# Four router steps a tile, a later rescaling of shared weights, and finishing listed apart from the gathers

### What does this kernel compute?

```python
nx = _rmsnorm(X, g2)
xf = nx.reshape(-1, d)
logits = xf @ Wr.T + expert_bias
rw = softmax(logits, axis=-1)
topw, topi = top_k(rw, 2)
topw = softmax(topw, axis=-1)
combine = sum(one_hot(topi, 8) * topw[..., None], axis=1)
shared = _swiglu(xf, sW1, sW2, sW3)            # silu(x @ w1.T) * (x @ w3.T) @ w2.T
h = silu(einsum('td,efd->etf', xf, eW1)) * einsum('td,efd->etf', xf, eW3)
eo = einsum('etf,efd->etd', h, eW2)
specialist = einsum('te,etd->td', combine, eo)
moe_out = (shared + specialist).reshape(B, S, d)
...
x = x + gb * (X + moe_out)
```

### Which lines change?

Only the order of the tail's side jobs is changed; no instruction is added or removed. The router of batch 1 is dealt in tuples of four instead of six (14 steps, 17 to 30, instead of 11), and the scatters start in step 30 instead of 28. `rescale` 2 and 3 (ScalarE copies the scaled down weights of the shared expert, VectorE forms their low part) move from steps 17 and 18 to 39 and 44. The combined list, in which `finish` of a tile stood three jobs behind its `gather`, becomes two lists: `finish` of batch 0 comes 2 steps sooner, and that of batch 1 comes 1 step sooner; the gathers of batch 1 are listed 2 steps sooner.

```diff
-def combine_jobs(b):
-    return [tuple(([("gather", b * NT + i)] if i < NT else [])
-                  + ([("finish", b * NT + i - NG + 1)] if i >= NG - 1 else [])) for i in range(NT + NG - 1)]
+def gather_jobs(b):
+    return [("gather", b * NT + i) for i in range(NT)]
+
+
+def finish_jobs(b):
+    return [("finish", b * NT + i) for i in range(NT)]
...
             (10, 1, [("rescale", 1)]),
-            (17, 1, [("rescale", 2), ("rescale", 3)]),
+            (38, 0.2, [("rescale", 2), ("rescale", 3)]),
             (20, 1, total_jobs(0)),
-            (17, 1, route_jobs(1, 6)),
-            (28, 3, scatter_jobs(1)),
+            (17, 1, route_jobs(1, 4)),
+            (30, 3, scatter_jobs(1)),
             (50, 1, total_jobs(1)),
-            (NT + NTI + 3, 0.5, combine_jobs(0)),
-            (NT + 2 * NTI + 3, 1, combine_jobs(1))]
+            (NT + NTI + 3, 0.5, gather_jobs(0)),
+            (NT + NTI + 8, 0.5, finish_jobs(0)),
+            (NT + 2 * NTI + 1, 1, gather_jobs(1)),
+            (NT + 2 * NTI + 5, 1, finish_jobs(1))]
```

### Where does the old version spend its time?

The page is one execution under the profiler, slowest core; times in us unless marked ns, Lnnn a source line. Parts: engine busy times, 40 slices in busy tenths (PEclk is TensorE's granted clock), DMA queues, the critical chain, the costliest instruction groups (busy, mean ns, idle before and its releaser), DMA issues.

```text
span 1410.5 us, 18718 instructions
## 1 busy us (share of the span) xinstructions
PE 1260.8 (89%) x5880; PEld 898.4 (64%) x5880; DVE 1087.1 (77%) x2304; ACT 876.6 (62%) x1399; POOL 412.5 (29%) x440
## 2 busy tenths in 40 slices
PE   3975768999999999999999999989988969999984
PEld 2433545666667666767756666656656858778873
DVE  4867768988988888898978887898856786557765
ACT  2645756767878667767797777667577624334431
POOL 0056421202211112211112112115731347833334
PEclk9988879999999999999999999999999989999997
DMA  5001036000000000000000002002213436634555
GB/s 202 8 1 60 1 119 239 9 5 5 8 4 9 4 5 5 8 5 9 5 5 12 20 16 81 16 5 80 89 47 117 156 108 208 200 122 149 150 146 149
DMA packets 64894, 91.23 MB, mean 65 GB/s; under 512 B 12704, under 2 KB 52705, under 8 KB 64545
## 3 DMA queue, kind: packets, MB, share of 16 engines
q1 hardware_dynamic: 45662, 55.27, 11.8%
q0 software_dynamic: 13920, 31.40, 7.7%
q10 hardware_dynamic: 5218, 3.39, 0.8%
HBM read 48.15 MB, written 41.80 MB: 64 GB/s over the span
## 4 chain that ended last, share of the span: by engine, by line
PE 66%; DVE 13%; ACT 9%; issue 6%; POOL 3%; DMA 2%; ACTq 1%; another core or an unknown queue 0%; POOLq 0%; DVEq 0%
PE PS L1977 10%; PE PS L1900 7%; PE PS L1903 7%; PE PS L1917 6%; PE PS L1920 6%; PE PS L1918 6%; PE PS L1852 6%; PE PS L2007 5%; DVE mx L1221 3%; DVE PL L1267 2%; PE PS L1838 2%; PE PS L1961 2%; PE PS L1990 2%; POOL xbuf L1640 2%; PE PS L1865 1%
## 5 line engine op out<-in xcount | busy, mean ns | idle before, releaser
L1221 DVE TENSOR_REDUCE mx<-PS 128x1 f32<-128x512 f32 x512 | 344.2, 684 | 48.0 <-PE PS L1852 45.2
L840 ACT ACTIVATE PT<-PS 128x1024 f32<-128x1024 f32 x256 | 262.3, 1025 | 188.6 <-PE PS L1903 184.8
L1267 DVE TENSOR_TENSOR PL<-PT,PH 128x512 fp32r<-128x512 f32 x512 | 361.6, 713 | 16.6 <-ACT PH L843 15.2
L843 ACT ACTIVATE PH<-PT 128x1024 fp32r<-128x1024 f32 x256 | 271.5, 1060 | 8.1
L1917 PE MATMUL PS<-PH,VH 128*65 128x512 f32 x512 | 213.2, 416 | 2.3 <-ACT OZ L854 2.3
L1920 PE MATMUL PS<-PL,VH 128*65 128x512 f32 x512 | 202.9, 396 | 0.0
L1918 PE MATMUL PS<-PH,VL 128*65 128x512 f32 x512 | 202.6, 396 | 0.0
L1852 PE MATMUL PS<-KA,Q 128*128 128x512 f32 x384 | 154.5, 412 | 13.5 <-DVE mx L1221 9.3
L1900 PE MATMUL PS<-Q,KA 128*128 128x512 f32 x384 | 129.5, 419 | 2.9 <-DMA Q<-mT 2.9
L1903 PE MATMUL PS<-Q,KB 65*128 65x512 f32 x384 | 122.3, 400 | 0.0
L1453 DVE TENSOR_TENSOR hg<-PS,sg 128x256 f32<-128x256 f32 x110 | 46.5, 423 | 79.5 <-ACT sg L945 66.2
(11 more groups left out here) (268 smaller groups left out, 2537.1 us busy)
## 6 DMA issues: line engine op xcount, KB each, us to landing
xbuf<-xT SPq DMA_DIRECT2D x26, 384.0 KB, 4.4
nxT<-in_wexp SPq DMA_DIRECT2D x9, 768.0 KB, 4.4
xg<-xbuf SPq DMA_DIRECT2D x52, 128.0 KB
ybuf<-nxT SPq DMA_DIRECT2D x44, 128.0 KB
ybuf<-yo SPq DMA_DIRECT2D x34, 128.0 KB
x<-in_x SPq DMA_DIRECT2D x8, 512.0 KB, 12.2
x_scratch<-x SPq DMA_DIRECT2D x2, 2048.0 KB, 7.3
nxT<-norm_scratch POOLq DMA_DIRECT2D x32, 128.0 KB
```

The lines of the kernel that those rows point to most:

```text
L840: act.activation(PT[:, gs % 4, :], PS[:, bk:bk + 2, :].rearrange("p a n -> p (a n)"), ACT.Exp, scale=0.125).then_inc(sem("pt"), 1)
L843: act.activation(PH[:, gs % 4, :], PT[:, gs % 4, :], ACT.Copy).then_inc(sem("pt_h"), 1)
L1221: dve.tensor_reduce(mx[:, qb % 2, i, c:c + 1], PS[:, k, :], AX, ALU.max).then_inc(sem("dve_out"), 1)
L1267: dve.tensor_tensor(PL[:, gs % 4, cols], PT[:, gs % 4, cols], phf[:, gs % 4, cols], ALU.subtract).then_inc(sem("pl"), 1)
```

### What were the times without the change?

| what | value |
|---|---|
| time, median of 3 runs | 1418.36 us (1413.89 to 1420.82) |
| the profiled execution | 1413.46 us, span 1410.5 us |
| TensorE matmul busy | 1260.8 us (89%) |
| VectorE busy | 1087.1 us (77%) |
| ScalarE busy | 876.6 us (62%) |
| GpSimd busy | 412.5 us (29%) |
| mean granted TensorE clock | 0.966 |

### What happened to the run time?

Change in run time: -0.49%.

The kernel after takes 1412.11 us (median of 12 runs, 1408.02 to 1419.67) against 1419.36 us before (12 runs, 1413.89 to 1424.92). The ratio is 0.9951 with a 95% interval of 0.9936 to 0.9967, so the change makes it about 7.0 us faster (4.7 to 9.1 us).

The account below looks back on a forecast made before the run. TensorE was taken to bound most of the tail, VectorE the router stretch. Terms of 4 and 2.5 us made 6.5 us, rounded up to 7 us for the copy; forecast 1411.0 us, range 1401.0 to 1420.0 us.

Parts of the forecast that it names:

- about one more tile before the totals end: Router stretch of the tail: about one more tile gets through before GpSimd's totals end; 2 to 5 us, say 4 us.
- three more router steps cost almost nothing behind the totals: Router stretch, after GpSimd's totals: three more router steps cost almost nothing, at 0.29 us an operation.
- the rescaling leaves the stretch, and ScalarE's copy for it gives a little more: Router stretch: the 2.82 us rescaling goes, helping one more tile through; ScalarE's copy adds a little, rounding 6.5 to 7 us.
- slots 2 us later, hidden by the lookahead of the loads: Before batch 1's loads: slots come about 2 us later, which the loads' seven steps of lookahead should hide.
- finishing one step sooner gives 2.5 us at the end: End of the tail, batch 1: the first finish one step sooner gives the fifth and last gather about 2.5 us.
- the first term: Router stretch: about one more tile through before GpSimd's totals end, with a little from ScalarE's copy, said to be 4 us.
- the second: End of the tail: finishing batch 1 one step sooner, put at about 2.5 us.

### Why was the prediction right, and which of its terms was off?

**The main cause.** The change gains because one more tile gets through VectorE while GpSimd computes the totals of batch 0 (eight operations on 128x1024 values, `total_jobs(0)`). Those totals keep GpSimd for about 23 us, and a VectorE operation with two operands in SBUF that meets one costs up to 2.9 us instead of 0.29 us. Six router operations a tile left TensorE waiting for VectorE for 10.3 us at a stretch and 2.7 us soon after; with four its waits there are 2.7, 1.2 and 5.5 us, 3.7 us less in sum. The ten tiles from the router's start (steps 17 to 27) took 44.0 us before and 40.05 us after. With the lists of gathers and finishing left as they were, and only the router dealt four operations a tile and the rescaling moved, they took 40.11 us; that kernel was 5.2 us faster (3.3 to 7.4), and the whole change 7.0 us (4.7 to 9.1). With the totals moved away and nothing else, the same ten tiles took 30.64 us and the router's comparisons 0.29 us each, which shows that the price is GpSimd's doing.

The Trainium skill says the same in "SBUF — State Buffer", section "Who interferes with whom": a VectorE instruction with two SBUF inputs contends with a GpSimd instruction that reads SBUF, and the later one is blocked until the first ends. By that rule, the trace of the kernel before agrees: a comparison that began 0.83 us into a total took 1.73 us and ended 0.16 us behind it, and the same line took 0.28 us without a total.

**Step: about one more tile before the totals end, worth 2 to 5 us, said to be 4 us.** Right. Before, step 19 ended 1.0 us behind the last total (1145.98 and 1144.94); after, step 20 ended with it (1143.98 and 1143.91). The ten tiles became 3.9 us shorter.

**Step: three more router steps cost almost nothing behind the totals.** Right: they cost nothing that shows; the four steps from 27 to 31 took 9.1 us after and 10.1 us before, and up to step 31 the gain is 4.9 us.

**Step: the rescaling leaves the stretch, and ScalarE's copy for it gives a little more.** This gave nothing that the stretch shows once the router goes by fours. The prediction counted the rescaling among the dear operations that go, and rounded its sum up from 6.5 to 7 us for the copy. With both moved and six router operations a tile, the ten tiles became 1.15 us shorter, since the next router operations were held in the rescaling's place. With four a tile and both left where they were, the ten tiles took 40.12 us; with both moved as well, 40.11 us. Whether moving them gives something elsewhere stays open: by time the fours alone are 0 to 4.5 us faster and the two together 3.3 to 7.4 us.

**Step: slots 2 us later, hidden by the lookahead of the loads.** The first scatter came 1.85 us later in the span, 2.6 us later counted from the end of step 17. The tiles that need the scattered rows show no added delay in this pair: the first five of batch 1, steps 56 to 60, took 17.28 us before and 17.24 us after. Yet from step 31 to the first gather of batch 1 the kernel after took 172.9 us and before 170.4 us. In the three kernels with later scatters it took 171.5 to 172.9 us (mean 172.3), in the three with the scatters and the totals in their old places 170.1 to 171.5 us (mean 170.7). The place of the loss differs: steps 41 to 55 took 43.9 us after (41.4 before), but 40.8 us in the kernel with the change's router part and the old lists, whose order is the same there and which lost 2.8 us in steps 56 to 65 instead. So what costs this time, which the prediction put at nothing, stays open.

**Step: finishing one step sooner gives 2.5 us at the end.** This is the term that was mis-sized. From the first gather of batch 1 to the end of the last one it took 54.5 us before and 53.0 us after, and 53.0 us with the new lists alone; over five kernels with the old list the mean is 54.7 us, so it is about 1.7 us, where 2.5 us were forecast. With the lists alone the fifth gather did start 2.75 us sooner behind the first, as forecast, but by the last gather part of that was gone again; in the kernel after, step 99, which holds the first finish, took 4.3 us (1.4 us before), and the gather started only 0.7 us sooner. By time, the lists alone are 1.3 us faster, and their interval (3.8 us faster to 1.4 us slower) doesn't exclude zero.

**The sum.** 4.9 us up to step 31 and about 1.7 us behind the first gather make 6.6 us, beside 7.0 us measured and 7.4 us predicted (the terms gave 6.5 us, rounded up to 7; the time put down is 7.4 us below the median of three runs that it started from). That the sum came so near is in part luck: the first term, said to be 4 us, was 0.9 us too small, the second 0.8 us too large. Between the two places the kernel after lost 2.5 us in the profiled execution, so that this pair of traces shows only 4.6 us in all; with the 1.6 us by which the means above differ it would be 5.0 us. The interval of the measured difference begins at 4.7 us.

### What carries over to other kernels?

When an operation on VectorE costs 2 to 3 us in one place and 0.3 us in another, look at what GpSimd does at that moment before counting operations; one cure is to let the two engines' two-operand work not meet. If they must meet, deal the VectorE side thinly, so that whole tiles pass between held operations; taking away a single held operation can give less than its row shows (here 1.15 us of 2.82 us), since the next one takes its place. Moving the GpSimd work away gave more in the stretch itself (13.4 us against 3.9 us), but it has to land where nothing waits for that engine: by time the two cures, 8.9 us (5.4 to 12.5) and 5.2 us (3.3 to 7.4), can't be told apart.

### What did the runs show of the hardware?

The hold depends on the operands, not on VectorE as a whole. In the kernel before, a GpSimd total ran from 1140.04 to 1142.44 (first row). VectorE's timeline beside it, and the comparison of its last row once more behind the totals:

```profile
1140.04 2.40 POOL L1666 TENSOR_TENSOR X<-X,w 128x1024 f32<-128x1024 f32 x1
...
1140.23 0.41 DVE L1459 TENSOR_TENSOR hl<-PS,hh 128x256 fp32r<-128x256 f32 x1
...
1140.56 0.27 DVE L1319 TENSOR_REDUCE rm<-oh 128x16 f32<-128x128 f32 x1
...
1140.87 1.73 DVE L1322 TENSOR_TENSOR oh<-oh,rm 128x128 f32<-128x128 f32 x1
...
1151.15 0.28 DVE L1322 TENSOR_TENSOR oh<-oh,rm 128x128 f32<-128x128 f32 x1
```

The subtraction with one operand in PSUM took 0.41 us and the reduction with one operand 0.27 us, as they do behind the totals (0.41 and 0.28 us); the comparison with two operands in SBUF took 1.73 us and ended 0.16 us behind the total.

A held operation can also cost more than the total it waits for: 2.89 us at 1138.69 in the kernel after, beside a total of 2.36 us that the trace starts only at 1139.07, just behind a DMA issue of GpSimd (spans on GpSimd are rough, so which of the two began the hold stays open).

TensorE paid a second time: it got no work from 1130 to 1140 in the kernel before, the granted clock from 1130 to 1140 and from 1140 to 1150 was 0.64 and 0.68 of 2.4 GHz, and the up projection that began at 1147.18 behind a wait ran most of its matmuls in 0.63 us each, the next one, from 1150.94, most of its own in 0.39 to 0.40 us, so at the 1.2 GHz level and then back at 2.4 GHz. The kernel after paid this too: 0.83 and 0.66, and 0.63 us for most matmuls of the up projection at 1145.18, behind its wait of 5.5 us.

VectorE's order up to step 17 is the same in all seven kernels, yet step 17 ended between 1123.83 and 1133.61 us. This scatter of 9.8 us is larger than the effect; differences of a few microseconds in the tail are read from a common event such as the end of step 17, not from the span.
